# A graph layer on one core: part loads and result stores between the row tiles of ScalarE's queue

## The chip, the cores and the metric

One NeuronCore of a Trainium2 chip runs the kernel. The metric is the device time of one execution in microseconds. The profile is that of one execution; its span runs from the first to the last instruction of the program.

## The reference, cut to what matters

There are 12500 nodes and 212500 edges, sorted by their target. `W_pre` is 128 x 128, `W_up` 128 x 64.

```python
def reference(x, src, dst, edge_attr_64, W_pre, b_pre, W_up, b_up):
    y = jnp.maximum(_layernorm(x, axis=-1), 0.0)               # 12500 x 64
    msg_in = jnp.concatenate([y[src], edge_attr_64], axis=1)   # 212500 x 128
    msg = jax.nn.relu(msg_in @ W_pre + b_pre)
    z_sum = jax.ops.segment_sum(msg, dst, num_segments=12500)
    deg = jax.ops.segment_sum(jnp.ones(dst.shape), dst, num_segments=12500)
    z = z_sum / jnp.maximum(deg, 1.0)[:, None]
    h = jax.nn.relu(z @ W_up + b_up) + y
    return x + jnp.where(deg[:, None] > 0, h, y)
```

## The kernel before

**Chunks.** The edges are worked off in 415 chunks of 512 edges (4 tiles `j` of 128), and 20 edges of a tail. Chunks 0 to 14 run ahead of the loops; the other 400 are 20 bodies (`i`, or body 0 to 19) of `SC` = 20 chunks (`u` = 0 to 19, or chunk 0 to 19 of the body). A chunk is gathered and loaded into `comb[k]`, one of `RING` = 10 buffers (L183): half of each row is the node's row of `h_table` (the normalized nodes, in HBM), half the edge's attributes. TensorE transposes it (`turn`, L655), DVE copies it to `comb_t` (L1010), TensorE multiplies by `W_pre` (L661), DVE makes the message (L1016) and a one-hot of the targets (L1003), TensorE sums the messages into a window of 64 nodes (L685), and DVE adds the window to `acc` (L1031).

**Who brings the nodes' rows.** GpSimd issues indirect gathers of 128 rows (L495), four for a chunk, after a wait until the chunk ten back is transposed (L521). From body 1 on the fourth tile of chunks `ROW_U` = 3, 10 and 17 isn't gathered: its 128 rows are fetched one by one at addresses loaded into registers (`load_offsets`, L302; `fetch_rows`, L310), rows 0 to 55 by SP and rows 56 to 127 by ScalarE. The fourth tile of chunk 18 is made on DVE from columns of the transposed nodes (L987, L995). So a body has 76 gathers.

**The queues.** SP (`load_body`, L423) issues in order, for each chunk, the load of its edges after a wait for the chunk ten back (L378, L325), then some 8 to 12 of its single rows (`rows_part`, L414), and twice in a body the indices for GpSimd (L321) and once `col_half` (L409). ScalarE does the work of the first 180 us, and from then on only `fetch_tile` (L602): for each of the three row tiles of a body it waits until the tile's buffer is free (L604; chunks 13 of the body before, 0 and 7 transposed), loads 28 addresses, fetches 28 rows, and so on up to 72.

**Results.** Every ten chunks 300 nodes are complete. For part `f` = 2i, at chunk 8 of body i, and 2i + 1, at chunk 18, DVE's `finish` (L1054) adds `x_part[k]` and `h_part[k]` (75 KB each, k = 0 or 1) into `xh` (semaphore `xh_made`), and `project_done` (L1034) takes TensorE's projection and makes `res[k]` (semaphore `res_ready`). `load_part` (L385) loads the two inputs, each a transfer of its own; `store_result` (L394) waits for `res_ready` and writes `res[k]` to HBM; `load_next_part` (L389) waits for `xh_made`, for the buffers are reused. All of this is issued by SP: after chunk 4's step of a body the store of 2i - 2 and the load of 2i - 1, after chunk 14's the store of 2i - 1 of the body before and the load of 2i, in `load_body`. After the last body SP stores 500 more nodes (L458) that DVE finishes last, and waits for all stores.

**Middle.** Between bodies 9 and 10 DVE and TensorE compute a flag (L1123 to L1133, L770) and do the tail of 20 edges.

Of the kernel before, what the change touches and what calls it, by code (L numbers as in the profile page):

```python
# [5 lines left out]
def gnn_kernel(nc, x, src, dst, edge, W_pre, b_pre, W_up, b_up, out):  # L6
# [39 lines left out]
    ROW_TILES = len(ROW_U)  # L46
# [37 lines left out]
    PIECES = [(0, 24), (24, 48), (48, 72), (72, NK + 1)]  # L84
# [6 lines left out]
    FIN = 2 * STEP_FIN  # L91
    FS, FP = 4, 75
    NP = 125
    LOOP_FIN = (STEPS - LAG) // 2
# [31 lines left out]
    h_table = nc.dram_tensor("h_table", [N, D], f32)  # L126
# [5 lines left out]
    with ExitStack() as ctx:  # L132
        def sb(name, shape, dt=f32):
            return ctx.enter_context(nc.sbuf_tensor(name, shape, dt))

        def sem(name):
# [80 lines left out]
        x_part, h_part, res = ([sb(f"{name}{k}", [NP, FS * D]) for k in range(2)] for name in ("x_part", "h_part", "res"))  # L217
# [34 lines left out]
        h_by_act, h_by_dve, h_stored = sem("h_by_act"), sem("h_by_dve"), sem("h_stored")  # L252
# [8 lines left out]
        row_src_in, row_off_made = sem("row_src_in"), sem("row_off_made")  # L261
# [19 lines left out]
        part_in = [sem(f"part_in{k}") for k in range(2)]  # L281
        stored = [sem(f"stored{k}") for k in range(2)]
        more_in, more_stored = sem("more_in"), sem("more_stored")
        staged, projected = sem("staged"), sem("projected")
        xh_made, f_max, f_inv, upd_made, res_ready = (
            sem("xh_made"), sem("f_max"), sem("f_inv"), sem("upd_made"), sem("res_ready"))
# [4 lines left out]
        def nodes_of(tensor, first, p, s=2):  # L291
            return tensor[bass.ds(first, s * p), :].rearrange("(s p) f -> p s f", s=s)

        def groups(tile, p, s):
            return tile[0:p, 0:s * D].rearrange("p (s f) -> p s f", s=s)
# [20 lines left out]
        def _(sp):  # L316
# [65 lines left out]
            for n in range(RAW, FIRST):  # L382
                load_next_edges(n, n % RING)

            def load_part(f, k):  # L385
                sp.dma_start(groups(x_part[k], FP, FS), nodes_of(x, f * FIN, FP, FS)).then_inc(part_in[k], 16)  # L386
                sp.dma_start(groups(h_part[k], FP, FS), nodes_of(h_table, f * FIN, FP, FS)).then_inc(part_in[k], 16)  # L387

            def load_next_part(f, k):  # L389
                if not isinstance(f, int) or f > 1:  # L390
                    sp.wait_ge(xh_made, f - 1)
                load_part(f, k)

            def store_result(f, k):  # L394
                sp.wait_ge(res_ready, f + 1)
                sp.dma_start(nodes_of(out, f * FIN, FP, FS), groups(res[k], FP, FS)).then_inc(stored[k], 16)  # L396

            def load_more():
                sp.wait_ge(h_stored, 16 * (len(PIECES) + 1))
                for e in range(2):  # L400
# [22 lines left out]
            def load_body(i):  # L423
                first = isinstance(i, int) and i == 0
                for t in range(SB):
                    if t % 2 == 0:
                        load_next_idx(SB // 2 * i + t // 2, t // 2)
                    for u in range(t * U, (t + 1) * U):
                        load_next_edges(SC * i + (FIRST + u), (U + u) % RING)
                        rows_part(i, u)  # L430
                        if u in COL_AHEAD and not first:
                            load_halves(i, COL_AHEAD.index(u))
                    if t == 0 and first:
                        load_more()
                    elif t == 0:
                        store_result(2 * i - 2, 0)
                        load_next_part(2 * i - 1, 1)
                    elif t == 2:
                        if not first:
                            store_result(2 * i - 1, 1)  # L440
                        load_next_part(2 * i, 0)

            load_body(0)
            sp.wait_ge(col_off_made, 2)
# [5 lines left out]
                load_body(i)  # L450
            for u in range(ROW_U[0]):
                rows_part(BODIES, u)
            load_next_part(LOOP_FIN - 1, 1)
            store_result(LOOP_FIN - 2, 0)
            store_result(LOOP_FIN - 1, 1)
            for e in range(2):
                sp.wait_ge(more_ready, e + 1)
                sp.dma_start(nodes_of(out, MORE0[e], MP, MORE[e]), more_res[e][:, :, :]).then_inc(more_stored, 16)  # L458
# [85 lines left out]
        @block.scalar  # L544
        def _(act):
            act.wait_ge(v_prep, 1)
            act.activation(eps_root[:, :], eps[:, :], ACT.Sqrt)

            def clear(row, first, past):
                act.activation(acc[:, row, first:past], zeros[:, 0:1].broadcast_to([P, past - first]), ACT.Copy  # L550
                               ).then_inc(acc_zero, 1)

            def normalize(g):
                first, past = PIECES[g]
                act.wait_ge(var_done, g + 1)
                act.activation(rstd[:, first:past], var[:, first:past], ACT.Sqrt, scale=1.0 / D, bias=eps[:, 0:1]
                               ).then_inc(std_done, 1)
                act.wait_ge(scale_done, g + 1)
                for k in range(first, first + BY_ACT):
                    last = act.activation(nodes[:, k, :], nodes[:, k, :], ACT.Relu,  # L560
                                          scale=rstd[:, k:k + 1], bias=shift[:, k:k + 1])
                last.then_inc(h_by_act, 1)

            def pair_root(b):
                rows = slice(2 * b * J, 2 * (b + 1) * J)
                act.wait_ge(e_var_done, b + 1)
                act.activation(e_rstd[:, rows], e_var[:, rows], ACT.Sqrt, scale=1.0 / D, bias=eps[:, 0:1]
                               ).then_inc(e_std_done, 1)

            clear(0, 0, HEAD)  # L570
            clear(1, 0, ZERO_PAST)
            normalize(0)
            normalize(1)
            pair_root(0)
            normalize(2)
            pair_root(1)
            normalize(3)

            def chunk(n, k):
                act.wait_ge(turned, n + 1)  # L580
                if not isinstance(n, int) or n >= 2:
                    act.wait_ge(multiplied, n - 1)
                act.activation(comb_t[k % 2][:, :, :], ps_t[k % 2][:, :].rearrange("p (j e) -> p j e", j=J), ACT.Copy  # L583
                               ).then_inc(evacuated, 1)

            def stage(first):
                own = acc[:, :, bass.ds(first, 2 * NP)].rearrange("q c (s p) -> q c s p", s=2)
                act.activation(groups_of_sums(sums, NP, 2), own, ACT.Copy).then_inc(staged, 1)

            for n in range(FIRST):  # L590
                if 2 <= n < PAIRS:
                    pair_root(n)
                chunk(n, n)
                if 0 <= n - ZERO0 < len(ZEROINGS):
                    if n == ZERO0:
                        act.wait_ge(rel_turned, 4)
                        act.wait_ge(base_turned, 1)
                        act.wait_ge(row_off_made, 2)
                    clear(*ZEROINGS[n - ZERO0])
            act.wait_ge(acc_zero, 2 + len(ZEROINGS))  # L600

            def fetch_tile(i, r):  # L602

                act.wait_ge(turned, SC * i + (FIRST + ROW_U[r] - RING + 1))  # L604
                act.sem_inc(act_rows_begun, 1)
                for first in range(ROW_SP, P, ROW_LOAD):
                    past = min(first + ROW_LOAD, P)
                    offsets = load_offsets(mybir.EngineType.Activation, i, r, first, past)
                    fetch_rows(act, offsets, r, first, past, rows_by_act[r])

            for d in (0, D):
                act.activation(w_twice[d:d + D, :], w_pre[0:D, :], ACT.Copy).then_inc(w_twice_made, 1)
            for t in range(TURNS):
                act.wait_ge(nodes_turned, t + 1)
                first, past = 4 * t * P, min(4 * (t + 1), PAIRS_OF_ROWS) * P
                act.activation(node_cols[:, first:past], ps_n[:, 0:past - first], ACT.Copy).then_inc(nodes_swapped, 1)

            act.wait_ge(h_stored, 16 * (len(PIECES) + 1))
            with act.Fori(1, BODIES) as i:
                for r in range(ROW_TILES):  # L620
                    fetch_tile(i, r)
            flag = act.value_load(n_outside[0:1, 0:1], min_val=0, max_val=FLAG_MAX)
            with act.If(flag > 0):
                with act.Fori(0, GT) as t:
                    act.wait_ge(g_turned, t + 1)
                    act.activation(comb_t[0][:, 0, 0:GE], ps_t[0][:, 0:GE], ACT.Copy).then_inc(g_evac, 1)
                with act.Fori(0, G_FIN) as b:
                    act.wait_ge(g_acc_done, 1)
                    act.wait_ge(projected, b + (LOOP_FIN + 2))
                    stage(b * 2 * NP)  # L630
            with act.Else():
                act.nop()
# [584 lines left out]
```

## Time and profile before

| | us |
|---|---|
| median of 3 runs | 2020.79 |
| lowest and highest run | 2019.38, 2029.65 |
| the profiled execution | 2019.84 |
| its span | 2018.0 |
| busy in it: TensorE matmul (PE) | 1573.1 |
| weight load (PEld) | 1373.3 |
| VectorE (DVE) | 1159.7 |
| ScalarE (ACT) | 65.3 |
| GpSimd (POOL) | 1503.8 |

The mean granted clock of TensorE is 0.782; in each stretch it is 1.00 (2.4 GHz) or 0.50 (1.2 GHz). Issuing a transfer isn't counted as busy, so SP has no busy time and ScalarE hardly any. In the views PE, DVE, ACT, POOL and SP are the engines and a "q" behind one is its sequencer, which issues transfers; `L310` is line 310 of the kernel.

### The profile page before, as it was taken

The numbers are of one execution on the slowest core, as the hardware profiler recorded it, in microseconds if no ns is written. First come the engines' busy times: TensorE is split into PE (matmuls) and PEld (weight loads), VectorE is DVE, ScalarE is ACT, GpSimd is POOL, SyncE is SP. The second block draws the span as 40 slices with busy tenths as digits, with TensorE's granted clock in tenths as the row PEclk, the third lists the DMA queues.
The fourth block names the chain that finished last, engine by engine and source line by source line (L and its number), as shares of the span: only waits on it lengthen the run. The fifth ranks groups of instructions, "written<-read, shape, count | busy, mean of one in ns | idle before, by whom it ended". The sixth has DMA issues, their size and how long they took to land.

```text
span 2018.0 us, 53064 instructions
## 1 busy us (share of the span) xinstructions
PE 1573.1 (78%) x10747; PEld 1373.3 (68%) x10747; DVE 1159.7 (57%) x4635; ACT 65.3 (3%) x120; POOL 1503.8 (75%) x1593
## 2 busy tenths in 40 slices
PE   1789888888787888878878886868787877768678
PEld 0678777777676777767667675757676766667567
DVE  7456646565555556555557464646474655555556
ACT  6320000000000000000000000000000000000000
POOL 7777777777777777777777777777777777777773
PEclk9799767777777868687778687867786877787788
DMA  6333333323332323332333333232323332323231
GB/s 184 73 65 67 65 61 60 64 60 63 60 63 60 68 58 65 60 64 57 63 60 64 62 63 61 59 64 60 61 62 63 60 64 57 64 60 65 58 68 35
DMA packets 383115, 130.73 MB, mean 65 GB/s; under 512 B 353509, under 2 KB 356227, under 8 KB 382675
## 3 DMA queue, kind: packets, MB, share of 16 engines
q1 hardware_dynamic: 323830, 74.59, 17.5%
q0 software_dynamic: 50720, 52.01, 13.4%
q14 instruction: 340, 2.79, 0.5%
q10 hardware_dynamic: 8208, 1.07, 0.3%
q8 instruction: 17, 0.28, 0.1%
HBM read 121.08 MB, written 6.41 MB: 63 GB/s over the span
## 4 chain that ended last, share of the span: by engine, by line
SPq 62%; issue 18%; PE 11%; DVE 4%; POOL 1%; DMA 1%; ACTq 1%; ACT 1%; DVEq 0%; POOLq 0%
SPq L310 37%; SPq L302 11%; SPq L325 10%; PE bank L685 4%; PE bank L661 4%; POOL comb L495 1%; PE bank L655 1%; ACTq L310 1%; ACT nodes L560 1%; SPq L321 1%; SPq L396 1%; SPq L386 1%; PE bank L696 1%; SPq L387 1%; DMA h_part<-h_table 1%
## 5 line engine op out<-in xcount | busy, mean ns | idle before, releaser
L495 POOL DMA_INDIRECT comb<-h_table,src_idx x1524 | 1443.3, 947 | 466.3 <-issue 453.8
L685 PE MATMUL bank<-onehot,msg 128*128 128x64 f32 x3320 | 568.1, 326 | 23.9 <-DVE msg L1016 6.4
L661 PE MATMUL bank<-w_pre,comb_t 128*128 128x128 f32 x3168 | 561.4, 333 | 4.3 <-ACT comb_t L583 4.3
L685 PEld LDWEIGHTS bank<-onehot,msg 128*128 128x128 f32 x3320 | 504.4, 232 | 68.5 <-DVE msg L1016 42.2
L661 PEld LDWEIGHTS bank<-w_pre,comb_t 128*128 128x128 f32 x3168 | 498.9, 239 | 4.4 <-issue 4.4
L655 PE MATMUL bank<-ident,comb 128*128 128x128 f32 x1660 | 328.1, 333 | 201.8 <-DMA comb<-h_table,src_idx 97.9
L1010 DVE COPY comb_t<-bank 128x512 f32<-128x512 f32 x400 | 274.7, 687 | 298.4 <-PE bank L655 291.2
L1016 DVE TENSOR_TENSOR msg<-bank,b_neg 128x512 f32<-128x512 f32 x415 | 286.3, 690 | 225.0 <-PE bank L661 204.8
L655 PEld LDWEIGHTS bank<-ident,comb 128*128 128x128 f32 x1660 | 247.2, 174 | 225.4 <-issue 193.7
L696 PE MATMUL bank<-onehot,ones_half 128*1 128x64 bf16 x1660 | 129.1, 205 | 147.5 <-DVE onehot L1003 93.4
L696 PEld LDWEIGHTS bank<-onehot,ones_half 128*1 128x1 bf16 x1660 | 67.6, 86 | 245.5 <-issue 221.4
L1003 DVE TENSOR_TENSOR onehot<-bank,rel_cols 128x256 f32<-128x256 f32 x415 | 175.2, 422 | 101.9 <-issue 84.4
L987 DVE COPY col<-nodes 128x1 f32 x2432 | 221.2, 147 | 5.7 <-issue 4.7
L1031 DVE TENSOR_TENSOR acc<-acc,bank 128x128 f32 x415 | 119.5, 288 | 133.6 <-PE bank L685 122.5
L704 PE MATMUL bank<-b_last,sums 1*75 1x65 f32 x320 | 61.6, 277 | 0.0
L703 PE MATMUL bank<-w_up,sums 128*75 128x65 f32 x320 | 60.4, 276 | 0.1
L1056 DVE TENSOR_TENSOR xh<-x_part,h_part 75x256 f32<-75x256 f32 x40 | 16.8, 419 | 68.4 <-DMA h_part<-h_table 68.4
L495 POOL DMA_INDIRECT comb<-in_x_dram,first_idx x40 | 39.6, 990 | 13.8 <-issue 11.9
L703 PEld LDWEIGHTS bank<-w_up,sums 128*75 128x75 f32 x320 | 40.1, 166 | 11.2 <-DVE sums L1052 1.2
L704 PEld LDWEIGHTS bank<-b_last,sums 1*75 1x75 f32 x320 | 37.5, 159 | 12.9
L673 PE MATMUL bank<-w_twice,col_h 128*128 128x128 f32 x38 | 12.8, 433 | 42.7 <-DVE col_h L995 42.7
L673 PEld LDWEIGHTS bank<-w_twice,col_h 128*128 128x128 f32 x38 | 8.0, 261 | 46.7 <-DVE col_h L995 46.5
(134 smaller groups left out, 313.3 us busy)
## 6 DMA issues: line engine op xcount, KB each, us to landing
comb<-h_table ACTq DMA_DIRECT2D x4104, 0.2 KB
comb<-in_edge_attr_dram SPq DMA_DIRECT2D x415, 128.0 KB
comb<-h_table SPq DMA_DIRECT2D x3192, 0.2 KB
comb<-h_table,src_idx POOLq DMA_INDIRECT x1524
x_part<-in_x_dram SPq DMA_DIRECT2D x40, 75.0 KB
h_part<-h_table SPq DMA_DIRECT2D x40, 75.0 KB
out_dram<-res SPq DMA_DIRECT2D x40, 75.0 KB
nodes<-in_x_dram SPq DMA_DIRECT2D x3, 768.0 KB, 10.1
```

What stands on the lines that cost most here:

```text
L302: offsets = nc.values_load_multi_w_load_instructions(bass.at_runtime_partition(row_off[0:1, r, first:past], i), engines=[kind], min_val=0, ...
L310: eng.dma_start(comb[slot][p:p + 1, ROW_J, 0:D].bitcast(mybir.dt.uint8), h_bytes[bass.ds(offsets[p], D * 4)].rearrange("(a b) -> a b", a=1 ...
L325: sp.dma_start(comb[k][:, :, D:F], edge_chunks[bass.ds(n, 1), :, :, :].rearrange("c p j f -> (c p) j f")).then_inc(edge_in[k], 16)
L495: pool.indirect_dma_start(out=comb[k][:, j, 0:D], out_offset=None, in_=table[:, :], in_offset=bass.IndirectOffsetOnAxis(ap=index[:, j:j + ...
L655: last = pe.transpose(ps_t[k % 2][:, j * P:(j + 1) * P], comb[k][:, j, :], ident[:, :])
L661: last = pe.matmul(ps_m[k % 2][:, j * F:(j + 1) * F], comb_t[k % 2][:, j, :], w_pre[:, :], start=True, stop=True)
L685: last = pe.matmul(ps_w[k % 2][:, 0:WIN], msg[k % 2][:, j, :], onehot[k % U][:, j, :], start=(j == 0), stop=(j == J - 1))
L696: pe.matmul(ps_w[k % 2][0:1, WIN:2 * WIN], ones_half[:, :], upper[:, j, 1::2], start=(j == 0), stop=(j == J - 1))
L987: copied = dve.tensor_copy(col[c][:, e:e + 1], node_cols[:, bass.ds(place, 1)])
L1003: dve.tensor_tensor(onehot[k % U][:, :, :], ps_iota.unsqueeze(1).broadcast_to([P, J, WIN]), rel.unsqueeze(2).broadcast_to([P, J, WIN]), AL ...
L1010: dve.tensor_copy(comb_t[k % 2][:, :, :], ps_t[k % 2][:, :].rearrange("p (j e) -> p j e", j=J)).then_inc(evacuated, 1)
L1016: dve.tensor_tensor(msg[k % 2][:, :, :], ps_m[k % 2][:, :].rearrange("p (j f) -> p j f", j=J), b_neg[:, :].unsqueeze(1).broadcast_to([P, J ...
```

## The change

The part loads and the result stores are issued by ScalarE. The functions `load_part`, `load_next_part` and `store_result` move from SP's block to ScalarE's with `sp` replaced by `act`; their calls leave `load_body` and the code after SP's loop. ScalarE loads parts 0 and 1 ahead of its last preparations, stores result 0 ahead of its loop, and issues the others between its three row tiles.

```diff
@@ SP: load_body @@
                     if t == 0 and first:
                         load_more()
-                    elif t == 0:
-                        store_result(2 * i - 2, 0)
-                        load_next_part(2 * i - 1, 1)
-                    elif t == 2:
-                        if not first:
-                            store_result(2 * i - 1, 1)
-                        load_next_part(2 * i, 0)
@@ SP: after the loop @@
             for u in range(ROW_U[0]):
                 rows_part(BODIES, u)
-            load_next_part(LOOP_FIN - 1, 1)
-            store_result(LOOP_FIN - 2, 0)
-            store_result(LOOP_FIN - 1, 1)
@@ ScalarE @@
+            def load_part(f, k):
+                act.dma_start(groups(x_part[k], FP, FS), nodes_of(x, f * FIN, FP, FS)).then_inc(part_in[k], 16)
+                act.dma_start(groups(h_part[k], FP, FS), nodes_of(h_table, f * FIN, FP, FS)).then_inc(part_in[k], 16)
+
+            def load_next_part(f, k):
+                if not isinstance(f, int) or f > 1:
+                    act.wait_ge(xh_made, f - 1)
+                load_part(f, k)
+
+            def store_result(f, k):
+                act.wait_ge(res_ready, f + 1)
+                act.dma_start(nodes_of(out, f * FIN, FP, FS), groups(res[k], FP, FS)).then_inc(stored[k], 16)
+
+            act.wait_ge(h_stored, 16 * (len(PIECES) + 1))
+            load_part(0, 0)
+            load_part(1, 1)
             for d in (0, D):
                 act.activation(w_twice[d:d + D, :], w_pre[0:D, :], ACT.Copy).then_inc(w_twice_made, 1)
...
-            act.wait_ge(h_stored, 16 * (len(PIECES) + 1))
+            act.wait_ge(row_off_made, 2)
+            store_result(0, 0)
             with act.Fori(1, BODIES) as i:
-                for r in range(ROW_TILES):
-                    fetch_tile(i, r)
+                fetch_tile(i, 0)
+                load_next_part(2 * i, 0)
+                fetch_tile(i, 1)
+                store_result(2 * i - 1, 1)
+                load_next_part(2 * i + 1, 1)
+                fetch_tile(i, 2)
+                store_result(2 * i, 0)
+            store_result(LOOP_FIN - 1, 1)
```

## Rows read from the trace of the kernel before

**Rows 1.** The page: the chain that ended last, shares of the span by engine.
```profile
SPq 62%; issue 18%; PE 11%; DVE 4%; POOL 1%; DMA 1%; ACTq 1%; ACT 1%; DVEq 0%; POOLq 0%
```

**Rows 2.** Line 495: durations min/median/max in ns; idle us before it, times.
```profile
L495 POOL DMA_INDIRECT comb<-h_table,src_idx x1524: 940/944/1242, 84.6 to 1991.6; - x191
...
  issue: 471.1, 1540
```

**Rows 3.** Line 655, idle us before it: 200 to 900, then 1200 to 1900.
```profile
  DMA comb<-h_table,src_idx: 89.0, 63
...
  DMA comb<-h_table: 67.6, 17
```

**Rows 4.** SP's order of time (start, us, what): its one such load a body.
```profile
1350.20 0.37 SPq L409 DMA_DIRECT2D col_half<-half_table  x1
1447.08 0.37 SPq L409 DMA_DIRECT2D col_half<-half_table  x1
```

**Rows 5.** Order of time: transpositions, and last gathers of their chunks, bodies 3, 4, 18.
```profile
468.00 1.11 PE L655 MATMUL bank<-ident,comb 128*128 128x128 f32 x4
469.06 0.94 POOL L495 DMA_INDIRECT comb<-h_table,src_idx  x1 [0.30 <-issue]
477.34 0.60 PE L655 MATMUL bank<-ident,comb 128*128 128x128 f32 x4
563.98 0.94 POOL L495 DMA_INDIRECT comb<-h_table,src_idx  x1 [0.31 <-issue]
574.72 1.00 PE L655 MATMUL bank<-ident,comb 128*128 128x128 f32 x4
1820.20 0.95 POOL L495 DMA_INDIRECT comb<-h_table,src_idx  x1 [0.30 <-issue]
1846.05 0.60 PE L655 MATMUL bank<-ident,comb 128*128 128x128 f32 x4
```

**Rows 6.** Order of time at the end: the last gather, chunks 17 and 19 transposed.
```profile
1991.63 0.94 POOL L495 DMA_INDIRECT comb<-h_table,src_idx  x1 [0.30 <-issue]
1999.69 0.66 PE L655 MATMUL bank<-ident,comb 128*128 128x128 f32 x4
2006.69 0.60 PE L655 MATMUL bank<-ident,comb 128*128 128x128 f32 x4
```

**Rows 7.** SP's order of time: the issues around the two places of a body.
```profile
1332.68 2.64 SPq L310 DMA_DIRECT2D comb<-h_table  x8
1337.26 0.58 SPq L325 DMA_DIRECT2D comb<-in_edge_attr_dram  x1
...
1378.38 2.65 SPq L310 DMA_DIRECT2D comb<-h_table  x8
1382.78 0.57 SPq L325 DMA_DIRECT2D comb<-in_edge_attr_dram  x1
```

**Rows 8.** A tile of rows on ScalarE's queue, and its chunk's transposition.
```profile
1350.74 27.45 ACTq L310 DMA_DIRECT2D comb<-h_table  x72
1393.41 1.11 PE L655 MATMUL bank<-ident,comb 128*128 128x128 f32 x4 [1.41 <-DMA comb<-h_table]
```

**Rows 9.** Lines 302 and 386: durations min/median/max in ns.
```profile
L302 ACTq TENSOR_LOAD <-row_off x171: 1235/1917/2177, 176.9 to 1982.6; - x171
L386 SPq DMA_DIRECT2D x_part<-in_x_dram x40: 352/353/1379, 137.9 to 1997.6; - x40
```

**Rows 10.** TensorE in order of time: the first tile of rows in body 1.
```profile
210.12 0.68 PE L655 MATMUL bank<-ident,comb 128*128 128x128 f32 x2 [2.22 <-DMA comb<-h_table]
```

**Rows 11.** DVE's waits for h_part (us, times, longest); one landing in the chain.
```profile
DVE xh L1056 <- DMA h_part<-h_table: 68.4, 22, 6.2
948.05 3.46 DMA h_part<-h_table
```

**Rows 12.** Pieces of the chain (start, us): the same matmuls in two stretches.
```profile
955.73 1.90 PE bank L685 x8
2007.64 1.10 PE bank L685 x8
```

More of the change, by code:

```diff
@@ L383, in _ @@
                 load_next_edges(n, n % RING)
[L385 to L396, printed above, removed]
             def load_more():
```

## The prediction

> **What bounds the kernel now.** I read the page's chain of waits first: 62% of the span lies on SP's queue [rows 1], so SP, which only issues transfers, looks like the bound. The view of GpSimd's gather line says otherwise [rows 2]. A gather takes 0.944 us, and before 1540 of them stands an idle time ended by "issue", 471.1 us in all, 0.306 us each, so a gather comes every 1.25 us. There are 1585 (1524, 60 for the first chunks, one for the tail), 1585 x 1.25 = 1981 us, and the last starts at 1991.63 [rows 6]: GpSimd works at its own pace from end to end. A body has 20 chunks of 4 gathers less 4, that is 76 x 1.25 = 95.0 us.
>
> Why does the chain name SP? TensorE's first operation on a chunk, L655, needs the gathers, the edges and, in three chunks of a body, the single rows. From 200 to 900 us its chief wait for data is for GpSimd's gather, 89.0 us; from 1200 to 1900 us it is for the single rows, 67.6 us [rows 3]. In the second half TensorE stands behind SP. SP's pace shows in a load that it issues once a body: 1350.20 to 1447.08 is 96.9 us [rows 4], 1.9 more than GpSimd's 95.0. SP starts ahead of need, uses that up in the first ten bodies, and then drags TensorE back by 1.9 us a body. The lag can be read off. In body 3 the last gather of chunk 19 starts at 469.06 and the chunk is transposed at 477.34: less 0.94 for the gather itself, 7.3 us. In body 18 the same for chunk 3 is 1820.20 and 1846.05, 24.9 us [rows 5]; 7.3 + 9 bodies x 1.9 = 24.4, which fits.
>
> So the end of the kernel is GpSimd's end, 1991.63 + 0.94 = 1992.6 us, plus TensorE's lag on the last chunk (transposed at 2006.69: 14.1 us [rows 6]), plus what follows (2018.0 - 2006.7 = 11.3 us). The lag falls to 14 us within body 19 because SP has no edges of later chunks left to load there. Only lag and tail, 25 us, can be won: the change removes none of the gathers.
>
> **The change, part by part.** *SP loses six issues a body* (two stores, four part loads) at two places, shown with their neighbours [rows 7]. At the first the rows end at 1335.32 and the next edge load starts at 1337.26, 1.94 us, where between rows and an edge load 0.26 us is usual: the block costs 1.68. At the second, 1381.03 to 1382.78 is 1.75, less 0.26 is 1.49. Together 3.2 us a body, with no wait in them. SP's pace becomes 96.9 - 3.2 = 93.7 us, under 95.0. What is late next for TensorE is GpSimd. The disturbance in the middle (DVE's and TensorE's flag work between bodies 9 and 10) stays; what it adds to the lag is worked off at 95.0 - 93.7 = 1.3 us a body, and faster in body 19, where before 11 us went. I therefore take TensorE to be back at its first-half lag at the end.
>
> *ScalarE gains the six.* A tile of rows takes it 27.45 us [rows 8], and of its three loads of addresses the first, 1.92 us, lies outside that [rows 9]: 3 x (27.45 + 1.92 + 0.1) = 88.4 us a body. With the six at SP's price it is 88.4 + 3.2 = 91.6 of 95.0 us. Queued behind each moved issue are the row fetches of the next tile. Their slack: the tile that starts at 1350.74 ends at 1378.2, and its chunk is transposed at 1393.41, 15.2 us later [rows 8]. At most 1.6 us of issue stands in front of a tile, and is hidden there. In body 1 it isn't: ScalarE comes late to its first tile, and TensorE waits 2.22 us for rows before 210.12 [rows 10]. The first store is now ahead of that tile (0.5 us), a store and two loads ahead of later ones. This makes TensorE's lag up to 2 us longer in bodies 1 and 2, where its ring of ten buffers, 47 us of gathers, still keeps GpSimd from noticing. Cost at the end: none.
>
> *The added waits on ScalarE.* The store of result 2i comes after the third tile, whose own start needs chunk 7 of the body transposed and whose fetch takes 27 us; the result is made at chunk 8. The store of 2i - 1 stands some eight chunks after its result at chunk 18 of the body before. The waits on `xh_made` are for values at least half a body old. All should be met on arrival: 0 us. If DVE were late by over 20 us, the next tile's rows would be held by as much.
>
> *The parts arrive earlier.* Now DVE waits 68.4 us in 22 places for `h_part`, which lands 3.46 us after SP issues it [rows 11]. In the new order the even part is issued about eight chunks before its use and the odd one about eleven, so these waits go. They don't enter the sum, since in the second half TensorE would stand behind SP's rows without them too. They are one more reason for the first-half lag.
>
> *Sum.* Last lag 14.1 to 7.3: -6.8 us. The tail ran mostly at the 2.4 GHz level, after TensorE had stood waiting for rows: eight matmuls of L685 took 1.10 us there, 1.90 at the 1.2 GHz level of 955.73 [rows 12]. If the new tail lies wholly at the low level, its 2.2 us of window sums, 1.0 of products and 2.5 of projections, 5.7 in all, cost up to 1.90 / 1.10 as much, less what was at the low level already: I put this at 3.0 us. If it doesn't, nothing. I take half, +1.5, since TensorE at GpSimd's heels waits in some chunks and not in others. The sum is -5.3 us: the profiled execution took 2019.84 us with a span of 2018.0, and comes to 2014.5 with 2012.7. The median of the runs, 2020.79, lies 0.95 higher; against it I forecast 2015.5.
>
> Bounds. Best: from chunk 17 to 19 the new end takes 7.0 us as before (1999.69 to 2006.69) instead of the 9.3 of body 3 (468.00 to 477.34) [rows 5, 6], so the lag is 5.0, with the tail unchanged: -9.1, 2011.7. Worst: the lag of body 4 (563.98 to 574.72, 9.8 us) [rows 5] and +3.0: -1.3, 2019.5.
>
> **A rule and the trace.** One of the six occupies SP's queue for 0.353 us and lands 3.46 us after its issue [rows 9, 11]. The Trainium skill, page "DMA: Bandwidth & Descriptors", section "Issuing engines are not separate DMA queues", says that starting DMAs from several engines saves only the time on the sequencer, which it calls usually small beside the transfer. By that rule alone nothing would be won here, 2020.8 us, which is rival A.
>
> **Rivals.** *A: nothing moves, 2020.8.* The pace of 96.9 us would be set not by SP's issue but by the transfers, whose number stays, or SP's and ScalarE's row fetches share something and SP slows by what ScalarE takes on. For it: 3.46 against 0.353. Against it: SP goes from issue to issue with no wait in the two places, 0.26 us after its rows at both ends [rows 7].
>
> *B: ScalarE becomes the late one, 2038.* It decides once a body of ScalarE's is over 95.0 us, that is once each of the six costs over (95.0 - 88.4) / 6 = 1.1 us on its queue. The longest such issue on SP took 1.379 us [rows 9]. At 1.35 each the body is 96.5 us; with no slack in body 1 [rows 10], 19 x 1.5 = 28 us come on the lag of 7.3. As nothing speeds ScalarE up in the last body, the last chunk is transposed near 2028 and the end is near 2038 to 2039. For it: a margin of only 3.4 us a body. Against: the median of these issues is 0.353 us, and each tile's start waits for a free buffer, where small delays are absorbed.
>
> *C: more is won, 2009.* TensorE follows at full clock to the end. The lag can't be under the time that data takes to be there; as the least I take the 2.1 us from SP's last row fetch to the transposition at 1999.69, and from 14.1 to 2.1 is -12.0 us, 2008.8. For it: GpSimd starts its last seven gathers 8.75 us ahead of its end and TensorE's last two chunks took 7.0 at full clock. Against: in body 3 they took 9.3, with the clock low after a full stretch.
>
> **How the numbers follow.** Forecast (-1.3 to -9.1 us) 0.66, A 0.13, B 0.10, C 0.11. Half a per cent, about what can be told from no change here, is 10.1 us: faster means under 2010.7. The forecast lies wholly in "same", as does A: 0.79. Faster is C, 0.11; slower is B, 0.10. The range leaves out B and about half of C: from 2009.5, past the best bound, to 2022.0, A with a microsecond of the runs' own spread. Predicted time 2015.5.
>
> **What would show it.** Right: GpSimd's gathers still 1.25 us apart and the last near 1991.6; SP's once-a-body load 95.0 us apart instead of 96.9, with waits for TensorE among SP's own; L655 waiting for gathers, not rows, after 1200 us; no wait for `h_part`; ScalarE's tiles still 27.4 us. Wrong: SP at 96.9 still (A); ScalarE's tiles over 95.0 us a body apart, their last rows shortly before each transposition (B); GpSimd's last gather later than 1993, for then the frame itself has moved.

## The result and the profile after

| | before | after |
|---|---|---|
| median, us | 2020.27 (4 runs, 2019.38 to 2029.65) | 2068.14 (4 runs, 2066.26 to 2073.86) |
| ratio, 95% interval | | 1.0241 (1.0222 to 1.026) |
| profiled execution, span | 2019.84, 2018.0 | 2069.74, 2067.9 |
| mean granted clock | 0.782 | 0.786 |

The forecast was 2015.5 with a range to 2022.0. The kernel became 48 us slower. First the page's chain of waits, to set against [rows 1].

```profile
ACTq 71%; issue 17%; PE 7%; DVE 3%; ACT 1%; DMA 0%; DVEq 0%; SPq 0%
ACTq L310 54%; ACTq L302 14%; PE bank L685 2%; PE bank L661 2%; ACT nodes L537 1%; ACTq L590 1%; ACTq L589 1%; ACTq L599 1%; PE bank L655 1%; DVE stats L836 1%; DVE msg L1016 0%; PE bank L696 0%; DVE onehot L1003 0%; PE bank L679 0%; DMA nodes<-in_x_dram 0%
```

The queue that holds TensorE has changed its name, from SP's to ScalarE's, and its row fetches L310 and address loads L302 are what fills it, far ahead of the moved issues L589, L590 and L599 (1% each). Next, ScalarE's queue in order of time over one body; the first tile of body 14 starts at 1458.69.

```profile
1391.10 29.34 ACTq L310 DMA_DIRECT2D comb<-h_table  x72
1420.62 0.38 ACTq L599 DMA_DIRECT2D out_dram<-res  x1
1421.19 0.38 ACTq L589 DMA_DIRECT2D x_part<-in_x_dram  x1
1421.65 0.41 ACTq L590 DMA_DIRECT2D h_part<-h_table  x1
1424.33 28.56 ACTq L310 DMA_DIRECT2D comb<-h_table  x72
1452.98 0.37 ACTq L599 DMA_DIRECT2D out_dram<-res  x1
1458.69 28.26 ACTq L310 DMA_DIRECT2D comb<-h_table  x72
1487.21 0.35 ACTq L589 DMA_DIRECT2D x_part<-in_x_dram  x1
1487.65 0.41 ACTq L590 DMA_DIRECT2D h_part<-h_table  x1
```

L599 is the store, L589 and L590 are the two loads of a part. Nothing here waits; one thing follows the other. The moved issues cost what was forecast, 0.35 to 0.41 us each. But a tile of rows takes 28.3 to 29.3 us, where it took 27.45 [rows 8], and from the store at 1452.98 to the next tile stand 5.3 us. The starts of ScalarE's first tiles, from body 1 to body 19, are 98.56 us apart on average, against GpSimd's 95.0. Last, GpSimd in order of time (its gathers are line 472 in this kernel) at the end of body 17 and at its own end; then two transpositions of TensorE's, that of the chunk whose buffer the gather at 1826.10 needs and the last one, to set against [rows 6]; then SP's issues just ahead of that gather.

```profile
1819.36 0.94 POOL L472 DMA_INDIRECT comb<-h_table,src_idx  x1 [0.30 <-issue]
1820.61 0.94 POOL L472 DMA_INDIRECT comb<-h_table,src_idx  x1 [0.30 <-issue]
1826.10 0.94 POOL L472 DMA_INDIRECT comb<-h_table,src_idx  x1 [4.55 <-DMA src_idx<-in_src_dram]
...
2018.98 0.94 POOL L472 DMA_INDIRECT comb<-h_table,src_idx  x1 [0.30 <-issue]
```

```profile
1818.74 1.11 PE L655 MATMUL bank<-ident,comb 128*128 128x128 f32 x4 [4.30 <-issue]
...
2056.98 0.60 PE L655 MATMUL bank<-ident,comb 128*128 128x128 f32 x4
```

```profile
1814.85 3.94 SPq L310 DMA_DIRECT2D comb<-h_table  x12
1821.77 0.41 SPq L321 DMA_DIRECT2D src_idx<-in_src_dram  x1
```

From 1820.61 to 1826.10 are 5.49 us where 1.25 is the pace. The buffer wasn't what held GpSimd: its chunk was transposed at 1819.85. What it waited for is what the row names, the indices of the new body. SP asked for them only at 1821.77, and by the trace's record of landings the last of them came at 1825.11. In the kernel before, the indices landed 4.0 us before this gather, and 20.3 us before that of body 9.

Eight such gaps, of 2.9 to 5.5 us, stand between 1135 and 1925 us, each before the first gather of a body, and together they are 27.0 us over the pace. In seven of them the gather starts 1.0 us after its indices have landed. Before the one at 1333.43 they had landed 2.95 us earlier, and what held it is open. SP is late with the indices because it follows TensorE too. They stand behind all that it issues for the body before, and before each load of edges it waits for a chunk to be transposed. Between 1135 and 1925 us it waits 27.3 us in 12 places for that and 17.3 us in 7 places for DVE, where in the kernel before it waits for nothing there. So ScalarE's pace reaches GpSimd by way of TensorE and SP. This is read from the traces alone; no run issues the indices earlier.

The accounts close: GpSimd's end moved from 1992.6 to 2019.9 (+27.3), the lag of the last chunk from 14.1 to 2057.0 - 2019.9 = 37.1 (+23.0), and what follows from 11.3 to 10.9. Together +49.9 us, the difference of the spans.

### The profile page after: what moved, and what is told of

Read it like the earlier page. It is cut to its first block, busy times and chain, and to the rows that moved or that the text cites. A ratio compares the mean times of both kernels' runs of the same rounds, so it can differ in the third digit from the quotient of the medians.

```text
span 2067.9 us, 53078 instructions
## 1 busy us (share of the span) xinstructions
PE 1535.8 (74%) x10747; PEld 1346.0 (65%) x10747; DVE 1153.6 (56%) x4635; ACT 65.4 (3%) x120; POOL 1503.8 (73%) x1593
## 4 chain that ended last, share of the span: by engine, by line
ACTq 71%; issue 17%; PE 7%; DVE 3%; ACT 1%; DMA 0%; DVEq 0%; SPq 0%
ACTq L310 54%; ACTq L302 14%; PE bank L685 2%; PE bank L661 2%; ACT nodes L537 1%; ACTq L590 1%; ACTq L589 1%; ACTq L599 1%; PE bank L655 1%; DVE stats L836 1%; DVE msg L1016 0%; PE bank L696 0%; DVE onehot L1003 0%; PE bank L679 0%; DMA nodes<-in_x_dram 0%
## 5 line engine op out<-in xcount | busy, mean ns | idle before, releaser
L685 PE MATMUL bank<-onehot,msg 128*128 128x64 f32 x3320 | 561.9, 323 | 28.7 <-DVE msg L1016 9.4
L685 PEld LDWEIGHTS bank<-onehot,msg 128*128 128x128 f32 x3320 | 499.2, 230 | 75.5 <-DVE msg L1016 51.3
L661 PE MATMUL bank<-w_pre,comb_t 128*128 128x128 f32 x3168 | 542.1, 325 | 4.3 <-ACT comb_t L560 4.3
L655 PEld LDWEIGHTS bank<-ident,comb 128*128 128x128 f32 x1660 | 251.9, 176 | 360.8 <-issue 343.9
L661 PEld LDWEIGHTS bank<-w_pre,comb_t 128*128 128x128 f32 x3168 | 481.0, 232 | 4.4 <-issue 4.4
L1003 DVE TENSOR_TENSOR onehot<-bank,rel_cols 128x256 f32<-128x256 f32 x415 | 175.2, 422 | 96.8 <-issue 80.1
L704 PE MATMUL bank<-b_last,sums 1*75 1x65 f32 x320 | 56.9, 259 | 0.0
L703 PE MATMUL bank<-w_up,sums 128*75 128x65 f32 x320 | 55.6, 257 | 0.0
L472 POOL DMA_INDIRECT comb<-h_table,first_idx x20 | 18.9, 943 | 7.6 <-issue 5.5
L537 ACT ACTIVATE nodes<-nodes,shift,rstd 128x64 f32<-128x64 f32 x68 | 23.0, 426 | 3.3 <-DVE shift L866 2.5
L527 ACT ACTIVATE acc<-zeros 128x2257 f32<-128x2257 f32 (+4 forms) x10 | 22.8, 2286 | 0.0
```

Of the source, the lines that this page charges most:

```text
L472: pool.indirect_dma_start(out=comb[k][:, j, 0:D], out_offset=None, in_=table[:, :], in_offset=bass.IndirectOffsetOnAxis(ap=index[:, j:j + ...
L655: last = pe.transpose(ps_t[k % 2][:, j * P:(j + 1) * P], comb[k][:, j, :], ident[:, :])
L661: last = pe.matmul(ps_m[k % 2][:, j * F:(j + 1) * F], comb_t[k % 2][:, j, :], w_pre[:, :], start=True, stop=True)
L685: last = pe.matmul(ps_w[k % 2][:, 0:WIN], msg[k % 2][:, j, :], onehot[k % U][:, j, :], start=(j == 0), stop=(j == J - 1))
L1003: dve.tensor_tensor(onehot[k % U][:, :, :], ps_iota.unsqueeze(1).broadcast_to([P, J, WIN]), rel.unsqueeze(2).broadcast_to([P, J, WIN]), AL ...
```

## The experiments

Two theories on why ScalarE's row fetches grew slower are named in what was expected. Theory 1: transfers of many rows on its own queue do it, either once and lastingly (1a) or in every body (1b). Theory 2: SP, freed of six issues, issues more densely and so slows ScalarE. A "row fetch" is one DMA of line 310; its time is that on the issuing queue.

All sums of ScalarE's body below are read in one way: the three tiles' lengths (first row to last), and the least gaps between them, which is what ScalarE needs when it isn't kept waiting. Before: 82.0 + (2.23 + 2.51 + 4.75) = 91.5 us. After: 85.9 + (3.35 + 3.84 + 5.22) = 98.3.

**Is SP's relief worth what was forecast?** Six issues left out of both queues, from part 2 on:

```diff
             def load_part(f, k):
-                sp.dma_start(...)  # two loads
+                if isinstance(f, int) and f < 2:
+                    sp.dma_start(...)  # two loads
+                else:
+                    sp.sem_inc(part_in[k], 32)
             def store_result(f, k):
                 sp.wait_ge(res_ready, f + 1)
-                sp.dma_start(...)
+                if isinstance(f, int) and f >= LOOP_FIN - 2:
+                    sp.dma_start(...)
+                else:
+                    sp.sem_inc(stored[k], 16)
```

> The part loads after the first two and the stores but the last two are left out altogether: neither queue issues them, SP raises their semaphores instead, so the results of most nodes are not stored. SP is relieved as in the change, ScalarE's queue is as before. Theory 1: ScalarE's row fetch 0.213 us, its body 91.5 us, SP's once-a-body load 95.0 us apart, TensorE no longer behind; time 2012 to 2017, as the forecast had it. Theory 2: ScalarE's row fetch 0.23 us as in the changed kernel, its body 95.4, time 2022 to 2030.

Measured: 2009.15 us, a little below the range of theory 1, ratio 0.9948 (0.9918 to 0.9978). SP's once-a-body load stands 93.4, 93.3 and 93.6 us apart between 1239 and 1519 us, where SP catches up after the middle (the forecast of its pace was 93.7), and TensorE's mean lag stays between 2.6 and 4.2 us from body 11 on, where it was 8 to 21. A row fetch of ScalarE's takes 0.213 us at the least, as before. So the first half of the prediction holds, and SP's denser issue doesn't slow ScalarE. The run takes away more than SP's issues: the transfers themselves are gone too, and DVE's waits for `h_part` with them, and it can't tell the three apart. The run with 52 rows and two bodies below relieves SP with all transfers in place.

**What slows the row fetch?** Parts 0 and 1 loaded by ScalarE ahead of its loop, everything else on SP as before:

```diff
+            act.wait_ge(h_stored, 16 * (len(PIECES) + 1))
+            for k in range(2):
+                act.dma_start(groups(x_part[k], FP, FS), nodes_of(x, k * FIN, FP, FS)).then_inc(part_in[k], 16)
+                act.dma_start(groups(h_part[k], FP, FS), nodes_of(h_table, k * FIN, FP, FS)).then_inc(part_in[k], 16)
             for d in (0, D):
                 act.activation(w_twice[d:d + D, :], w_pre[0:D, :], ACT.Copy).then_inc(w_twice_made, 1)
```

> The kernel before, with parts 0 and 1 (four transfers of 75 KB) issued once by ScalarE ahead of its loop; all later parts and all stores stay with SP. In the changed kernel one row fetch of ScalarE takes 0.229 to 0.235 us on its queue where before it took 0.213, and with 216 a body that is 3.5 to 4.5 us. Theory 1a, a lasting state of the queue that a transfer of many rows sets once: 0.229 or more here too, ScalarE's body 91.5 + 3.9 = 95.4 us, time 2022 to 2030. Theory 1b, it takes such transfers in every body: 0.213, 2020. Theory 2, ScalarE's issue slows because SP, freed, issues more densely: SP isn't freed here, 0.213, 2020.

The time was 2017.9 us, ratio 0.9984 (0.9959 to 1.001), below the 2022 to 2030 expected, and the row fetch 0.229. The rows of the line that issues them, durations min/median/max in ns, of the changed kernel and of this one:

```profile
L310 ACTq DMA_DIRECT2D comb<-h_table x4104: 228/235/720, 179.6 to 2045.9; - x196
```

```profile
L310 ACTq DMA_DIRECT2D comb<-h_table x4104: 228/229/610, 178.4 to 1987.2; - x196
```

In the kernel before the same row reads as follows.

```profile
L310 ACTq DMA_DIRECT2D comb<-h_table x4104: 213/214/667, 179.2 to 1989.2; - x196
```

Four loads, done at 115 us, made all 4104 fetches of the next 1870 us slower by 15 ns. Theory 1a holds, to my surprise. The tiles grow from 82.0 to 84.8 us a body, not by the 3.9 expected, and the time doesn't move since 84.8 + 9.3 = 94.1 is still under 95.0.

Then two parts of the change alone. Only the two stores moved:

> Only the two stores of a body move to ScalarE, to the places of the change; the four part loads stay with SP. Theory 1 (transfers of many rows on its queue slow ScalarE's row fetches): 0.23 us for a row fetch, ScalarE's body 91.5 + 0.9 + 3.9 = 96.3 us, SP's 96.9 - 1.1 = 95.8, time 2030 to 2040. Theory 2 (SP's denser issue slows it): only a third of SP's relief, so 0.219 at most, ScalarE's body under 94, time 2016 to 2020.

2025.27 us, ratio 1.0028 (0.9995 to 1.0061), so the time lies below theory 1's range; but its row fetch is 228/234/724 ns and its body 85.1 + 11.0 = 96.1 us, as that theory had it. And the changed kernel with each of the six cut to one row (`p, s = (1, 1)` in the loop, which leaves most of the data out):

> The changed kernel with each of the six transfers of a body cut to a single row of 256 bytes, in the same places with the same waits, so most part loads and stores are left out; the four loads ahead of the loop keep their size. Theory 1 with the size as cause in every body: 0.213 us for a row fetch, ScalarE's body 91.5 + 6 x 0.33 = 93.5 us, time 2012 to 2018. Theory 1a (a lasting state from the four large loads ahead of the loop) and theory 2 (SP's denser issue): 0.229 to 0.235, ScalarE's body 97.5, time 2045 to 2060.

2030.57 us, ratio 1.0046 (1.0015 to 1.0076), with 228/229/719 ns and 84.6 + 11.6 = 96.2 us. The fetches were slow, but the time fell well short of the 2045 to 2060 expected: that range took the body for 97.5. Against the changed kernel the six one-row transfers give back 1.3 us of the tiles, since the median there is 0.235 and here 0.229, and 0.8 of the gaps.

**Which loads do it?** In the next runs the kernel before gets one more load on ScalarE's queue, once, ahead of the loop, of n rows of 256 bytes into n partitions of a tile that nothing else uses:

```diff
+            act.dma_start(spare[0:n, 0:D], x[0:n, :]).then_inc(spare_in, 16)
+            act.wait_ge(spare_in, 16)
             for d in (0, D):
```

n = 1:

> The kernel before, with one more load on ScalarE's queue ahead of its loop: a single row of 256 bytes. Four loads of 75 KB there had raised its row fetches from 0.213 to 0.229 us for the whole run. If any load of another kind does this: 0.228 to 0.235. If it takes a load of many rows or partitions: 0.213. The time stays within 2017 to 2022 in both cases, since SP is the pace.

n = 16, 48, 64 and 75:

> The kernel before with one more load on ScalarE's queue ahead of its loop: 16 rows of 256 bytes into 16 partitions. One row left its row fetches at 0.213 us, four loads of 300 rows raised them to 0.229. Two ideas: any load of many rows does it (0.229 here), or it hangs on how many rows fall to each of the DMA engines that share a load, and with one each it is as the single row (0.213). Time 2015 to 2022 in both.

> The same with 48 rows into 48 partitions. If any load of many rows does it, 0.229; if it is the count for each DMA engine that matters, and an odd one above all (three rows each here, against twenty of the 300), it may stay at 0.213.

> The same with 64 rows into 64 partitions, four for each of 16 engines: 0.229 if any load of many rows does it, and also if an even count for each engine does.

> The same with 75 rows into 75 partitions, the partition count of the moved transfers: 0.229 if any load of many rows does it; 0.213 if the count for each engine decides (five each of 15 engines, odd).

And 16 and 64 once more:

> The kernel before with one load of 16 rows on ScalarE's queue ahead of its loop, a second time. If the load decides the issue time of the row fetches, 0.229 us again; if it is chance from one execution to the next, 0.213 is as likely.

> The same with one load of 64 rows, a second time. If the load decides, 0.213 us again; if it is chance, 0.229 may come.

| rows in the one load | row fetch min/median, ns | three tiles, us | time, us |
|---|---|---|---|
| none (before) | 213/214 | 82.0 | 2019.84 |
| 1 | 213/214 | 82.0 | 2016.85 |
| 16; again | 228/229; 228/229 | 84.4; 84.3 | 2016.46; 2019.03 |
| 48 | 228/229 | 84.6 | 2017.58 |
| 64; again | 213/214; 213/214 | 82.0; 82.2 | 2018.32; 2015.8 |
| 75 | 228/229 | 84.5 | 2020.92 |

It isn't chance: both repeats agree. It isn't how many rows there are either, for 64 goes with 1, and 16 with 75. The loads differ in nothing but n, so something in the load's shape decides, once and for the rest of the run. What it is stays open. The idea of an even count for each DMA engine is wrong as it was put. Turned round, it isn't ruled out: if the engines share a load as assumed above, 16, 48 and 75 partitions are one, three and five for each, all odd and all slow, and 64 are four, even and fast. The moved loads have 75 partitions as well. The single row, which then occupies one engine alone, would be a case of its own. No run was made to test this.

**Does the changed kernel recover without it?** Its transfers cut to 64 partitions (64 x 4 nodes in place of 75 x 4, so 44 of 300 nodes are left out), all else as changed:

```diff
-                act.dma_start(groups(x_part[k], FP, FS), nodes_of(x, f * FIN, FP, FS)).then_inc(part_in[k], 16)
+                act.dma_start(groups(x_part[k], 64, FS), nodes_of(x, f * FIN, 64, FS)).then_inc(part_in[k], 16)
```

> The changed kernel with its part loads and stores cut from 75 to 64 partitions, so that 44 of 300 nodes are neither loaded nor stored; places, waits and the count of issues stay. If the row fetch's issue hangs on the shape of the transfers: 0.213 us, ScalarE's body 98.3 - 3.9 = 94.4, under GpSimd's 95.0, time 2009 to 2020. If the issue is slow whatever the transfers are: 0.229 to 0.235, body 98, time 2055 to 2068.

Half of it came: the fetch is back at 213/214/710 ns and the tiles at 82.8 us, 3.1 less. But the issue of one 64-partition transfer takes 0.61 to 0.69 us (medians of the three kinds) where one of 75 takes 0.35 to 0.42, so the gaps grew from 12.4 to 14.3, and the body is 97.1, not 94.4. The time, 2047.46 us, ratio 1.0115 (1.0079 to 1.0151), fits that body and not my range, 2009 to 2020.

**The turn of the loop.** The changed kernel with two bodies to a pass of ScalarE's loop:

```diff
-            with act.Fori(1, BODIES) as i:
+            def rows_body(i):
                 fetch_tile(i, 0)
                 ...
+
+            rows_body(1)
+            with act.Fori(1, BODIES // 2) as b:
+                rows_body(2 * b)
+                rows_body(2 * b + 1)
```

> The changed kernel with two bodies to a pass of ScalarE's loop (body 1 ahead of it), so that its branch comes nine times and not nineteen. In the traces so far ScalarE stands 4.75 us between the third tile and the next first, where it stands 2.24 between others: about 2.9 us of it are the turn of the loop, which the prediction left out. Theory (ScalarE's own queue is the pace, and the turn is a term of it): its body falls from 98.3 to 96.8 us on average, alternating, and the time to 2030 to 2045, as in the run with the six transfers cut to one row, whose body was 96.6. Rival (the pace is set by the transfers or by waits on results, the turn is hidden): 2066 as the changed kernel.

2040.81 us, ratio 1.0097 (1.0074 to 1.012), against 1.0241 for the changed kernel. The gap between the third tile and the next first is 2.9 us where no branch stands in it and 5.2 where one does; the bodies' mean is 97.02. The price was in the trace of before all along: ScalarE's branch in it, as the view of its line gives it, and the next instruction.

```profile
L619 ACTq COMPARE_BRANCH  x1: 50/50/50, 1408.1 to 1408.1; - x1
L619 ACTq FUSED_REGOPS  x1: 50/50/50, 1411.0 to 1411.0; - x1
```

Nearly 3 us lie here between a branch of 50 ns and the instruction behind it, and 2.4 to 3.1 in every body. The same loop with the 64-partition transfers:

> The same with two bodies to a pass of ScalarE's loop. With fast row fetches ScalarE's body is 94.4 - 1.5 = 92.9 us and both queues are under 95.0: time 2007 to 2013, as with the six transfers left out. With slow ones it is 96.7 as in the changed kernel with two bodies, time 2030 to 2041.

2015.99 us (10 runs), ratio 0.9967 (0.9952 to 0.9983), above the 2007 to 2013 expected, a range that left out the dearer issue of 64 partitions. Its tiles take 82.4 us a body and its first tiles start 95.44 us apart. At that the whole loss is gone.

**Load moved the other way.** If either queue over 95.0 us drags TensorE, the kernel before should gain by giving ScalarE four rows of each tile, provided that its body stays under 95.0:

```diff
-    ROW_SP = 56
+    ROW_SP = 52
```

> The kernel before with 52 instead of 56 rows of each tile fetched by SP and 76 instead of 72 by ScalarE. SP's body falls from 96.9 by 12 x 0.324 = 3.9 to 93.0 us, ScalarE's rises from 91.5 to 95.4, 0.4 over GpSimd's 95.0. Theory (either queue over 95.0 us drags TensorE, and nothing else does): a lag of 5 to 10 us at the end, time 2010 to 2015. Rival (the two queues slow each other and moving work between them gives nothing): 2018 to 2022.

> The same with two bodies to a pass of ScalarE's loop: ScalarE's body 95.4 - 1.5 = 93.9, SP's 93.0, both under GpSimd's 95.0. Theory: TensorE at GpSimd's heels, as with the six transfers left out, time 2007 to 2012. Rival (the loop's turn is hidden): as the run with 52 rows alone.

With 52 rows alone the time was 2042.71 us, ratio 1.0097 (1.0063 to 1.0132): a loss, where I had expected a gain. ScalarE's tiles take 87.1 us, 1.2 more than the 82.0 + 3.9 assumed (0.7 of it in the third load of addresses of each tile, which brings 20 and not 16), and with 9.3 of gaps its body needs 96.4; its starts are 96.8 apart. With two bodies to a pass besides, the starts are 95.0 apart, TensorE is at GpSimd's heels, and the time is 2015.22 us (10 runs, 2007.09 to 2021.15), ratio 0.9973 (0.9958 to 0.9988), above the 2007 to 2012 expected. Of the versions that leave nothing out and have an interval, this has the lowest ratio. The end of its profiled execution, which at 2007.09 us was the fastest of the ten: the last gather, and the last chunk's transposition.

```profile
1992.00 0.94 POOL L495 DMA_INDIRECT comb<-h_table,src_idx  x1 [0.30 <-issue]
```

```profile
1994.48 0.63 PE L658 MATMUL bank<-ident,comb 128*128 128x128 f32 x4
```

The lag is 1.5 us in this execution, from 14.1 before.

The runs in which SP has less to do line up by one number, the mean distance of ScalarE's first tiles. (The kernel before, at 95.50, isn't among them, for there SP's 96.9 drags TensorE.) Distance, lag and GpSimd's end are those of the profiled execution, the ratio is that of the medians. The two can be some microseconds apart: the profiled execution took 2034.49 us against a median of 2025.27 with only the stores moved, and 2016.75 against 2009.15 with the six left out.

| run | us a body | last lag, us | GpSimd's end | ratio |
|---|---|---|---|---|
| six left out | 94.59 | 8.1 | 1991.4 | 0.9948 |
| 52 rows, two bodies | 95.00 | 1.5 | 1992.9 | 0.9973 |
| changed, 64 partitions, two bodies | 95.44 | 8.1 | 1992.1 | 0.9967 |
| only stores moved | 96.42 | 26.5 | 1990.7 | 1.0028 |
| six of one row | 96.63 | 26.5 | 1989.9 | 1.0046 |
| 52 rows | 96.80 | 32.5 | 1992.6 | 1.0097 |
| changed, two bodies | 97.02 | 34.7 | 1995.0 | 1.0097 |
| changed, 64 partitions | 97.40 | 36.7 | 1999.8 | 1.0115 |
| the change | 98.56 | 37.1 | 2019.9 | 1.0241 |

From 95.4 to 97.4 us the lag grows with it. Near 37 us it stops, for from there on SP's indices come too late, and what ScalarE's pace adds goes to GpSimd's end: 1.16 us a body more over 18 bodies is 21 us, and the end moves by 20.1. Gaps of this kind stand before body 19 with two bodies to a pass, before 18 and 19 with 52 rows, and before 17 to 19 with 64 partitions.

## Why the prediction was wrong, point by point

*What bounds the kernel.* Right for the kernel before: GpSimd's 95.0 us a body is the frame, and SP's 96.9 the reason for the lag. That the frame holds only while SP brings the indices in time was not seen.

*SP loses six issues.* Right, as the run with the six left out shows: 93.4 us, TensorE back at its first-half lag, a last lag of 8.1 us where 7.3 was forecast, 0.52% won. Between the medians of that chip, 2018.68 and 2009.15, it is -9.5 us against a forecast of -5.3; the interval of the ratio, -4.4 to -16.6 us, holds both.

*ScalarE gains the six.* This step failed. It gave a body of 88.4 + 3.2 = 91.6 us; it is 98.3. Three terms make up the difference. The six issues themselves were well priced: the gaps grew by 12.4 - 9.5 = 2.9 us, not 3.2. The base was wrong: 88.4 stood for 91.5, since I took 2.02 us for each gap between tiles, from an address load alone, where the trace has 4.75 in the third place, most of it the loop's branch. That 3 us was most of the margin of 3.4. And the row fetches grew slower, 85.9 - 82.0 = 3.9 us over three tiles, a term that no row of before shows for ScalarE. With the right base alone the body would be 91.5 + 2.9 = 94.4, by this estimate just under 95.0, and the sign of the forecast might have stood; the slower fetch took it over. "Queued behind each moved issue are the row fetches" asked only what the issue delays, not whether it changes them.

*Slack of ScalarE's tiles, and the added waits.* The waits were met, as forecast: the gap of the store and two loads is 3.84 to 4.00 us in every body, with no wait in it. The 15 us of slack is no protection against a pace: 3.6 us a body would eat it in some four bodies.

*The waits for `h_part`.* They went, as forecast, and no wait for it stands in the list of after. What they were worth by themselves no run shows.

*Rival B* had the mechanism, the place and the sign, with a chance of 0.10. Its trigger was misplaced: it asked for issues of over 1.1 us each, and they took 0.35 to 0.42. Its price, 2038, took a body of 96.5 us; at 98.56 TensorE, and SP behind it, fall so far back that GpSimd waits for its indices, and GpSimd's end, fixed in every case I had worked out, moves by 27.3 us. No step of the prediction led from ScalarE to GpSimd this way. "GpSimd's last gather later than 1993" was listed as what would prove the frame wrong, and it came at 2018.98.

*Rival A* fell: the time moved by 48 us. The rule beside it stands on the Trainium skill's page "DMA: Bandwidth & Descriptors", section "Issuing engines are not separate DMA queues": issuing from several engines saves only the time on the sequencer, usually small beside the transfer. Small it is in this trace too, 0.353 us against 3.46, and yet the queues' time per body is what the runs line up by, since two queues stand within 4 us of GpSimd's 95.0.

## What to carry to other kernels

A queue that is to take more work needs its own budget per pass of the loop, from one start to the next where nothing makes it wait, with the gap at the loop's branch read and not assumed; busy times and issue durations miss it. Where several queues run within a few per cent of the engine that sets the frame, moving work is a trade between margins of 2 to 4 us, and a pace that is too slow adds up over the passes: 98.56 against 95.0 us over 18 bodies is 64 us, of which 48 came through here. What a late engine holds up may reach the others by a small load that nobody counted, here GpSimd's indices, issued by a queue that was itself waiting. And a move can change the price of what was there: measure the issue time of the old transfers beside the new ones.

## What was not expected of the hardware

On ScalarE's queue the issue of a one-row DMA took 213 ns at the least until a load of 16, 48 or 75 rows, or four of 300, had gone through the same queue, and 228 ns for the rest of the run after it; one of 1 or 64 rows left it at 213, and so did the transfers of 64 partitions by 4 rows in every body. After the moved part loads the median was 235. SP's, which carries loads of many rows in every kernel, was 224 at the least. Its median was 228 where it issued part loads in every body and 225 where it didn't. And a DMA over 64 partitions of 4 rows takes longer to issue, 0.61 to 0.69 us, than one over 75, 0.35 to 0.42. What in the shape decides either was not found. The turn of the loop is dear on both queues, 2.4 to 3.1 us from the branch to the next instruction in the kernel before, where on GpSimd it is 0.2.
